# Feed-forward tokens in two buffers, output bias added to them in the middle of a batch

### What does this kernel compute?

```python
def _L0_ffn_ref(x, U1, V1, b1, U2, V2, b2):
    P = jnp.einsum('bsd,dr->bsr', x, U1)          # 512 -> 128
    H = jax.nn.gelu(jnp.einsum('bsr,rf->bsf', P, V1) + b1)   # 128 -> 2048, tanh form
    Q = jnp.einsum('bsf,fr->bsr', H, U2)          # 2048 -> 128
    return jnp.einsum('bsr,rd->bsd', Q, V2) + b2  # 128 -> 512

x = x + _L0_xattn_ref(_layernorm(x), ctx_1024, ctx_1024, ...)
x = x + _L0_ffn_ref(_layernorm(x), U1, V1, b1, U2, V2, b2)
```

### Which lines change?

The feed-forward phase uses both halves of the tensor `vc` as token buffers, batch j in half j mod 2, and y is gone: the bias is added in place, and the last addition reads the token buffer. A load of batch j+1 waits for the output quarter of batch j-1 that read the same place (in batch 0 for nothing). GpSimd first computes rstd of the next batch, and makes its four additions once VectorE has made half of the batch's 16 subtractions. The loop of the middle batches holds two batches instead of one.

```diff
--- before.py
+++ after.py
@@ -961,9 +961,8 @@
         GENS = 3
 
         u1, v1, u2, v2, b1c, b2_row = kept.u1, kept.v1, kept.u2, kept.v2, kept.b1c, kept.b2_row
-        ident, ones_row, minus_half, xa, xn = kept.ident, kept.ones_row, kept.minus_half, kept.xa, kept.xn
+        ident, ones_row, minus_half, xa, xn = kept.ident, kept.ones_row, kept.minus_half, (kept.vc[:, 0, :, :], kept.vc[:, 1, :, :]), kept.xn
         b2_all = sb("b2_all", [P, D])
-        y = sb("y", [P, NT, D])
         result = sb("result", [P, NT, D])
         xnT = sb("xn2T", [P, 2, NK, S], F32R)
         pT = sb("pT", [P, 2, S], F32R)
@@ -1017,52 +1016,56 @@
 
         T_AT = {12: 0, 13: 1, 14: 2, 15: 3}
 
+        def steps(eng, step):
+
+            step(0, 0, False)
+            with eng.Fori(0, (B - 2) // 2) as pair:
+                step(pair * 2 + 1, 1, False)
+                step(pair * 2 + 2, 0, False)
+            step(B - 1, 1, True)
+
         block = ctx.enter_context(nc.Block())
 
         @block.sync
         def _(sp):
-            def load(j, t):
-                sp.dma_start(xa[:, t, :], x1_dram[bass.ds(j, 1), t * P:(t + 1) * P, :].rearrange("a p d -> (a p) d")).then_inc(x_loaded, 16)
-
-            def step(j, last):
+            def load(j, odd, t):
+                sp.dma_start(xa[odd][:, t, :], x1_dram[bass.ds(j, 1), t * P:(t + 1) * P, :].rearrange("a p d -> (a p) d")).then_inc(x_loaded, 16)
+
+            def step(j, odd, last):
                 if not last:
                     for t in range(NT):
-                        sp.wait_ge(y_ready, j * NT + t + 1)
-                        load(j + 1, t)
+                        if not (isinstance(j, int) and j == 0):
+                            sp.wait_ge(evacuated, use(j - 1, False, ("o", t)) + 1)
+                        load(j + 1, 1 - odd, t)
                 for t in range(NT):
                     sp.wait_ge(evacuated, use(j, last, ("o", t)) + 1)
                     sp.dma_start(out[bass.ds(j, 1), t * P:(t + 1) * P, :].rearrange("a p d -> (a p) d"),
                                  result[:, t, :]).then_inc(stored, 16)
 
-            with sp.Fori(0, B - 1) as j:
-                step(j, False)
-            step(B - 1, True)
+            steps(sp, step)
             sp.wait_ge(stored, 16 * NT * B)
 
         @block.gpsimd
         def _(pool):
             def rstds(done):
-                wait_apart(pool, y_ready, NT, mv_done, done * NT + NT)
+                wait_apart(pool, evacuated, 1, mv_done, done * NT + NT)
                 pool.tensor_scalar(varp[:, :], mv[:, :, 1], EPS, None, ALU.add).then_inc(var_done, 1)
                 pool.wait_ge(var_done, done + 1)
                 pool.tensor_tensor(rstd[:, :], varp[:, :], minus_half[:, :], ALU.pow).then_inc(rstd_done, 1)
 
-            def step(j, last):
+            def step(j, odd, last):
+
+                if not last:
+                    rstds(j)
                 if isinstance(j, int) and j == 0:
                     pool.wait_ge(evacuated, 1)
                 else:
-                    pool.wait_ge(x_loaded, j * (16 * NT))
                     pool.wait_ge(normed, j * NT)
-                    pool.wait_ge(evacuated, use(j, False, STEP[0]))
+                pool.wait_ge(h_split, j * NF + NF // 2)
                 for t in range(NT):
-                    pool.tensor_tensor(y[:, t, :], xa[:, t, :], b2_all[:, :], ALU.add).then_inc(y_ready, 1)
-                if not last:
-                    rstds(j)
-
-            step(0, False)
-            with pool.Fori(1, B - 1) as j:
-                step(j, False)
-            step(B - 1, True)
+                    pool.tensor_tensor(xa[odd][:, t, :], xa[odd][:, t, :], b2_all[:, :], ALU.add).then_inc(y_ready, 1)
+
+            steps(pool, step)
 
         @block.scalar
         def _(act):
@@ -1101,10 +1104,7 @@
                 if not last:
                     p_hi(j)
 
-            step(0, False)
-            with act.Fori(1, B - 1) as j:
-                step(j, False)
-            step(B - 1, True)
+            steps(act, step)
 
         @block.vector
         def _(dve):
@@ -1121,18 +1121,18 @@
                 dve.wait_ge(rounded, splits(j, NT) + 1)
                 minus(pT[:, 1, :], bank(j, False, "p")[:, :], pT[:, 0, :]).then_inc(evacuated, 1)
 
-            def norm_stats(done, t):
+            def norm_stats(done, odd, t):
                 dve.wait_ge(x_loaded, done * (16 * NT) + 16 * NT)
-                nc.vector.bn_stats(stats[:, t, :], xa[:, t, :]).then_inc(stats_done, 1)
+                nc.vector.bn_stats(stats[:, t, :], xa[odd][:, t, :]).then_inc(stats_done, 1)
 
             def mean_and_variance(done):
                 for t in range(NT):
                     wait_apart(dve, evacuated, 1, stats_done, done * NT + t + 1)
                     nc.vector.bn_aggr(mv[:, t, :], stats[:, t, :]).then_inc(mv_done, 1)
 
-            def normalise(done, t):
+            def normalise(done, odd, t):
                 dve.wait_ge(rstd_done, done + 1)
-                nc.vector.tensor_scalar(xn[:, t, :], xa[:, t, :], mv[:, t, 0:1], rstd[:, t:t + 1],
+                nc.vector.tensor_scalar(xn[:, t, :], xa[odd][:, t, :], mv[:, t, 0:1], rstd[:, t:t + 1],
                                         ALU.subtract, ALU.mult).then_inc(normed, 1)
 
             dve.wait_ge(gen_ready, 1)
@@ -1141,18 +1141,18 @@
                 tile_lo(None, t)
             p_lo(None)
 
-            def step(j, last):
+            def step(j, odd, last):
                 tiles = j * NF
                 for m in range(NF):
                     dve.wait_ge(h_rounded, tiles + m + 1)
                     minus(hT[:, m % RING, 1, :], gelu[:, m % RING, :], hT[:, m % RING, 0, :]).then_inc(h_split, 1)
                     if not last:
                         if 4 <= m < 4 + NT:
-                            norm_stats(j, m - 4)
+                            norm_stats(j, 1 - odd, m - 4)
                         if m == 4 + NT - 1:
                             mean_and_variance(j)
                         if 8 < m <= 8 + NT:
-                            normalise(j, m - 9)
+                            normalise(j, 1 - odd, m - 9)
                         if m in T_AT:
                             tile_lo(j, T_AT[m])
                 dve.wait_ge(q_rounded, j + 1)
@@ -1164,12 +1164,9 @@
                 for t in range(NT):
                     dve.wait_ge(gen_ready, use(j, last, ("o", t)) + 1)
                     dve.wait_ge(y_ready, j * NT + t + 1)
-                    nc.vector.tensor_tensor(result[:, t, :], bank(j, last, ("o", t))[:, :], y[:, t, :], ALU.add).then_inc(evacuated, 1)
-
-            step(0, False)
-            with dve.Fori(1, B - 1) as j:
-                step(j, False)
-            step(B - 1, True)
+                    nc.vector.tensor_tensor(result[:, t, :], bank(j, last, ("o", t))[:, :], xa[odd][:, t, :], ALU.add).then_inc(evacuated, 1)
+
+            steps(dve, step)
 
         @block.tensor
         def _(pe):
@@ -1229,10 +1226,7 @@
                     ps = claim(j, last, ("o", t))
                     summed(ps, [(qT[:, i, t * P:(t + 1) * P], v2[:, i2, :]) for i, i2 in TERMS]).then_inc(gen_ready, 1)
 
-            step(0, False)
-            with pe.Fori(1, B - 1) as j:
-                step(j, False)
-            step(B - 1, True)
+            steps(pe, step)
 
 
 # ---- launch: one core; inputs and outputs as the reference has them ----
```

### What does the profiler show before the change?

The page is one execution under the profiler, slowest core; times in us unless marked ns, Lnnn a source line. Parts: engine busy times, 40 slices in busy tenths (PEclk is TensorE's granted clock), DMA queues, the critical chain, the costliest instruction groups (busy, mean ns, idle before and its releaser), DMA issues. The chain is left out here.

```text
span 1135.9 us, 23204 instructions
## 1 busy us (share of the span) xinstructions
PE 1032.2 (91%) x7952; PEld 777.4 (68%) x7952; DVE 683.1 (60%) x1904; ACT 704.3 (62%) x1837; POOL 175.3 (15%) x170
## 2 busy tenths in 40 slices
PE   5999999899998989998898999899557999999998
PEld 4676677677666767776676777677345777777776
DVE  5546466566745555665556467455544677776775
ACT  3556576566656656666566665666741776666665
POOL 1000021021002102100210120020141022222211
PEclk9899999999999999999999999999867999999999
DMA  7200111101111020111101111000502022222111
GB/s 250 84 1 1 39 38 41 72 2 52 63 38 41 36 66 14 48 66 38 41 29 48 38 48 66 1 1 29 177 1 74 1 75 74 74 74 74 57 53 37
DMA packets 33714, 58.59 MB, mean 52 GB/s; under 512 B 5698, under 2 KB 6210, under 8 KB 33476
## 3 DMA queue, kind: packets, MB, share of 16 engines
q1 hardware_dynamic: 33604, 57.17, 14.9%
HBM read 40.39 MB, written 16.78 MB: 50 GB/s over the span
## 5 line engine op out<-in xcount | busy, mean ns | idle before, releaser
L634 DVE CUSTOM_DVE_ANT_0 score_ps<-score_ps,causal_add 128x128 f32<-128x128 f32 (+3 forms) x512 | 238.8, 518 | 120.7 <-PE score_ps L847 120.7
L503 ACT ACTIVATE turned<-ring 128x512 f32<-128x512 f32 (+1 forms) x256 | 134.7, 565 | 244.6 <-PE ring L854 244.6
L511 ACT ACTIVATE probs<-score_ps,shift 128x128 f32<-128x128 f32 (+3 forms) x512 | 266.3, 551 | 26.5 <-DVE shift L640 26.5
L854 PE MATMUL ring<-ident,probs 128*128 128x128 f32 x1280 | 184.4, 281 | 11.2 <-DVE xnT L617 3.4
L854 PEld LDWEIGHTS ring<-ident,probs 128*128 128x128 f32 x1280 | 144.9, 142 | 51.8 <-issue 20.9
L794 PE MATMUL ring<-xnT,wqT 128*128 128x512 f32 x384 | 111.9, 427 | 22.6 <-DVE xnT L617 18.8
L446 POOL TENSOR_TENSOR attnT<-attn,attnT 128x512 fp32r<-128x512 f32 x31 | 39.9, 1286 | 595.6 <-ACT attnT L525 595.6
L1112 DVE TENSOR_TENSOR hT<-gelu,hT 128x512 fp32r<-128x512 f32 x128 | 103.6, 830 | 35.0 <-ACT hT L1096 34.3
L847 PE MATMUL score_ps<-k,q 32*128 32x512 f32 (+3 forms) x1024 | 99.3, 480 | 24.2 <-ACT probs L511 17.2
L511 ACT ACTIVATION_READ_ACCUMULATOR probs<-score_ps,shift 128x1 f32 x512 | 118.0, 230 | 0.0
L1089 ACT ACTIVATE gelu<-psf,b1c 128x512 f32<-128x512 f32 x128 | 88.4, 691 | 45.9 <-PE psf L1184 43.8
(11 more groups left out here) (114 smaller groups left out, 1283.8 us busy)
## 6 DMA issues: line engine op xcount, KB each, us to landing
vc<-in_ctx_dram SPq DMA_DIRECT2D x8, 1024.0 KB, 5.3
xbuf<-in_x_dram SPq DMA_DIRECT2D x8, 1024.0 KB, 5.4
xres<-in_x_dram SPq DMA_DIRECT2D x8, 1024.0 KB, 5.3
x_scratch<-xres SPq DMA_DIRECT2D x32, 256.0 KB, 2.0
vc<-x_scratch SPq DMA_DIRECT2D x32, 256.0 KB, 2.8
out_dram<-result SPq DMA_DIRECT2D x32, 256.0 KB, 2.1
probs<-in_L_xattn_Wk_dram SPq DMA_DIRECT2D x1, 1024.0 KB, 7.9
probs<-in_L_xattn_Wq_dram SPq DMA_DIRECT2D x1, 1024.0 KB, 7.2
```

The costliest lines, as they stand in the source:

```text
L503: nc.scalar.activation(turned[:, (slot - 1) % 2, j, 0:width], bank(kind, ("t", slot, j))[:, 0:width], ACT.Copy).then_inc(leaves(kind, ("t" ...
L511: done = nc.scalar.activation(probs[:, par, h, c0:c1], score_ps[:, h, c0:c1], ACT.Exp, scale=SCALE, bias=shift[:, par, h, i:i + 1], accum_ ...
L634: done = nc.vector.tensor_tensor_reduce(out=score_ps[:, h, c0:c1], in0=score_ps[:, h, c0:c1], in1=causal_add[:, S - (c1 - c0):S], scale=1. ...
L854: done = nc.tensor.transpose(ps[:, n * P:(n + 1) * P], probs[:, (slot - 1) % 2, h, col:col + P], ident[:, :])
```

### What were the times without the change?

| | us |
|---|---|
| median of three runs | 1140.31 |
| the profiled execution's own time | 1137.68 |
| its span in the profile | 1135.9 |
| one middle batch of the feed-forward phase (first y addition at 1040.99 to the next batch's at 1073.10) | 32.11 |
| TensorE busy in a 32 us stretch of it (970 to 1002) | 31.25 |
| VectorE busy in the same stretch | 23.55 |
| ScalarE busy in the same stretch | 22.05 |
| GpSimd busy in the same stretch | 7.80 |

### What happened to the run time?

Change in run time: +0.52%.

The changed kernel takes 1144.67 us, median of 22 runs (1139.89 to 1150.7), against 1139.2 us of the kernel before, median of 22 runs (1135.76 to 1144.78). The ratio is 1.0052, 95% interval 1.0036 to 1.0068: slower by half a per cent, where 1135.5 us and a gain were predicted. The profiled execution took 1146.49 us, its span is 1144.7 us. Of the 8.8 us between the two spans, 3.35 lie ahead of the feed-forward phase, in code that the change leaves alone: the copy of the output bias starts at 871.57 us before and 874.92 us after, and in the experiments' profiles anywhere from 871.87 to 878.41 us, so that part is taken as scatter between executions: the medians less the phase's length in the profile (259.1 us before, 264.6 us after, up to the first output addition of the last batch) are 880.1 us for both kernels.

A forecast was written before the change was run, and what follows sets the result against it. TensorE was taken to bound the stretch. Gains of 0.65 us a batch (3.9 us over six middle batches) and about 1.2 in the last, less 0.3 in the first, gave 4.8 us less: 1135.5 us, between 1130.5 and 1140.5.

The forecast's parts named there:

- TensorE bounds the stretch, and what makes it wait is what can be won: Feed-forward batch: TensorE is busy about 31.2 of 32.11 us, so only its waits can be gained.
- The start of a batch loses about 1.45 us to the additions and the late loads: Batch start: first transposes come about 1.45 us late, 1.15 in matmuls and 0.31 waiting for normalised tokens; both should go.
- The last batch, which has no normalisation: End of the feed-forward phase: the last batch was to gain about 1.2 us.
- The additions in the second half cost VectorE 1.4 to 1.8 us: From about the end of rstd: three or four hT subtractions grow about 0.45 us each; 0.65 us gain a batch taken.
- the less likely half: Second half of a batch: normalisations grow as well, leaving a gain of 0.2 us a batch instead of 0.9.
- The first batch loses about 0.3 us: Batch 0: its additions now overlap nothing, so about 0.3 us is lost there.
- The strongest way to slower: Second half: normalisations and all subtractions stretch, VectorE sets the pace, batches end 0.6 us later, about 1144.5 us; slower 0.10.

### Why was the prediction wrong?

The prediction was 1135.5 us, faster than before; measured were 1144.67 us, slower. The main cause of the slowdown is that GpSimd's four additions, moved to the middle of a batch, meet four VectorE instructions in a row that they hold up, two normalisations (0.54 to 1.5 us) and two subtractions (0.69 to 1.77 us), in a stretch in which TensorE has to wait for their results. With only the additions moved on, behind the batch's last subtraction, everything else of the change kept, a middle batch took 30.60 us instead of 32.50 and the kernel 1129.42 us, 0.9895 of the kernel before. The overlap in the middle costs 1.90 us a batch; the change won only about 1.4 us a batch by what it took away at the start (32.02 us before, less 30.60), so 0.47 us a batch is lost in batches 3 to 6.

- **TensorE bounds the stretch, and what makes it wait is what can be won.** Right. With the additions behind the last subtraction a batch takes 30.60 us, and TensorE was busy 31.99 of 32.1 us there.
- **The start of a batch loses about 1.45 us to the additions and the late loads.** Right in mechanism and size. Later additions and early loads together are worth 1.42 us a batch (32.02 us before, less 30.60 with the additions behind the last subtraction). With the additions put back at the start and the early loads kept, a batch took 31.58 us: about 0.44 us is the loads, 0.98 us the overlap. The last batch, which has no normalisation, gained 1.14 us, predicted 1.2. Four of its subtractions grew by 3.7 us together and none of it showed: with the additions behind the last subtraction it took 27.10 us, against 27.12.
- **The additions in the second half cost VectorE 1.4 to 1.8 us, of which part fits into idle time, so a batch still gains 0.2 to 0.9 us.** This step failed, in the size of the growth and in which instructions grow. It took 0.45 us as the growth of a subtraction, the mean of five merged into one row (5.74 us). Taken apart, the five were 1.15, 1.74 and 1.77 us and two of 0.69: only three met GpSimd, and one that meets it fully grows by 1.05 to 1.08 us. It also gave growing normalisations 0.7 us of cost a batch and made them the less likely half; two of them grew by 0.96 to 0.98 us each, 1.9 us a batch, and two subtractions, not three or four, by 2.2 us. VectorE's extra work was 4.1 us a batch, against 1.4 to 1.8 us that the sum had for the subtractions. It had also counted six or seven subtractions in the second half, where the trace has eight. In the early stretch the same growth partly fell into time in which VectorE waited for ScalarE anyway (once the additions are gone, 0.40 us before each of the second to fifth subtractions); in the middle stretch VectorE goes from one instruction to the next and the transposes wait on its result, 1.05 us for the second of them.
- **The first batch loses about 0.3 us.** Wrong by the same step: it lost 1.90 us, since its additions had overlapped nothing that they hold up. With the additions behind the last subtraction it took 38.45 us, as before the change (38.48 us).
- **The strongest way to slower: normalisations and subtractions stretch together and VectorE sets the pace, 0.6 us a batch, 1144.5 us.** In mechanism this is what happened, but for the number of subtractions, which was two. That the time came so close (1144.67 us) is in part luck: the figure is what 0.6 us for each of seven batches gives, and measured were 1.90 us more in the first batch, 1.09 and 1.74 in the next two, 0.47 in each of four and 1.14 less in the last. It was treated as the unlikely case, with a chance of 0.10, although the trace of the kernel before already had the price. In its attention phase the same instruction, a normalisation of 128x512 from SBUF to SBUF, starts seven times while a GpSimd operation on 128x512 runs, and takes 1.40 to 1.51 us there; its other 25 records are 0.53 to 0.54 us. These rows stand outside the phase that the change touches, and the prediction did not use them.

```profile
95.85 1.27 POOL L446 TENSOR_TENSOR attnT<-attn,attnT 128x512 fp32r<-128x512 f32 x1 [23.83 <-ACT attnT L525]
95.89 1.51 DVE L611 TENSOR_SCALAR xbuf<-xbuf,mv,rstd 128x512 f32<-128x512 f32 x1
97.33 0.53 DVE L611 TENSOR_SCALAR xbuf<-xbuf,mv,rstd 128x512 f32<-128x512 f32 x1
```

All 32 of them (min/median/max in ns):

```profile
L611 DVE TENSOR_SCALAR xbuf<-xbuf,mv,rstd x32: 534/536/1512, 17.3 to 701.7; 128x512 f32<-128x512 f32 x32
```

The Trainium skill, SBUF — State Buffer, section "Who interferes with whom", says that a VectorE instruction with two SBUF inputs contends with a GpSimd instruction that reads SBUF, that `tensor_scalar` is among the operations that can run in a two-port mode, in which VectorE contends with GpSimd, and that a VectorE instruction with at most one SBUF input outside those modes does not. The traces agree: subtractions of two SBUF operands went to 1.77 us, normalisations (`tensor_scalar`) to 1.5 us, and subtractions with one operand in PSUM stayed at 0.68 to 0.69 us beside the additions. No row shows the mode in which the normalisations ran. By that rule they could have been put among the stretched instructions from the start. The section also says that the later instruction is blocked for the whole of the other one. The measurement is milder: four additions of 1.24 us each (4.96 us for four at the phase's start) and four VectorE instructions of 2.46 us together would take 7.4 us one after another, and took 6.4 us. Counted from start to start, without the overlap of neighbouring records, it is about 7.0 us against 6.3.

One thing stays open. Batches 1 and 2 of the changed kernel (the second and third) lost 1.09 and 1.74 us instead of 0.47. There the first statistics waited 0.45 and 0.80 us for the loads, rstd took 1.46 and 1.33 us instead of 1.04, and the first transposes waited 0.95 and 1.16 us. The doubled loop alone, put into the kernel before, does not do it (32.30 and 31.88 us for these batches), nor do early loads and doubled loop with the additions behind the last subtraction (30.61 and 30.60 us) or at the batch's start (31.57 and 31.59 us). It was not tried why the loads came late there; a later rstd moves the whole held-up stretch back, which fits the extra microsecond but was not shown by itself.

### What carries over to other kernels?

Before GpSimd work is moved, list the VectorE instructions that it will lie beside, by where their operands are: those with two operands in SBUF and normalisations from SBUF to SBUF grew by about 1 us each, those that read PSUM did not grow. Put it beside the latter, here the q and p steps at the end of a batch, even if another place has more idle time on GpSimd, or where VectorE has idle time enough for the growth and TensorE does not wait, as in the last batch. Look for the price in the whole trace and not only in the phase that changes: a minimum, median and maximum of 0.53, 0.54 and 1.51 us for one kind of instruction is such a price. And take a merged row apart before its mean is used: 5.74 us for five hid three instructions at up to 2.6 times their length and two untouched ones.

### What did the runs show of the hardware?

- In the held-up stretch VectorE and GpSimd alternate: the additions start at 1063.32, 1064.58, 1066.00 and 1067.69 us, the four VectorE instructions at 1063.38, 1064.83, 1066.52 and 1067.94. Each of these grew by about 1 us, whether it takes 0.54 or 0.69 us alone. The additions grow as well: a single record is 1.27 to 1.31 us with the additions behind the last subtraction, where nothing grows, and 1.30, 1.47, 1.73 and 1.47 us in this batch.
- How much is lost depends on what lies between: with the additions begun after 14 subtractions, the last two subtractions, with a PSUM-reading low half between them, grew by 0.08 and 0.49 us; in the last batch, with none between, by 0.59 and 1.07 us.
- GpSimd's 128x4 power for rstd took 1.04 us where no hT subtraction was under way when it started, and 1.32 to 1.46 us where one was.
